# Pairing the last rotated score product on half the array's rows, and moving the query products ahead of the transposes

### What does this kernel compute?

```python
q_lat  = einsum('bhsd,hdr->bhsr', q_nope, wuk)        # 128 latent columns
q_rope = rope(c_q @ w_q_up_rope)                      # 64 columns per head
scores = einsum('bhsr,btr->bhst', q_lat, c_kv) + einsum('bhsd,btd->bhst', q_rope, k_rope[:, 0])
scores = where(causal, scores / sqrt(192), finfo.min)
out_lat = einsum('bhst,btr->bhsr', softmax(scores), c_kv)
out = einsum('bhsr,hdr->bhsd', out_lat, wuv) ... @ w_out
```

### What was edited?

The second rotated product takes 64 partitions only: the high query rows by the low keys (the product of the two low parts is dropped). For row blocks 3 and 1 the query is read from its own half, for blocks 2 and 0 from a new copy `q_more` in the other half, so that blocks 3 and 2, and blocks 1 and 0, use different halves of the array and different banks. These products follow all the others of the head. The bank layout of the scores, the counts of scores and maxima that are waited for, and the order of the ring's uses change with it; query products stand ahead of the transposes on TensorE.

```diff
-SBANK = {3: (0, 0), 2: (1, 0), 1: (2, P), 0: (2, 0)}
+SBANK = {3: (0, 0), 2: (1, 0), 1: (2, 0), 0: (1, 3 * P)}
...
 def ring_uses(n):
...
-    if 0 <= n < N:
-        out += [(t[0], n) for t in TPARTS]
     if 0 <= n + 2 < N:
         out.append(("q", n + 2))
         if n % 2 == 0:
             out.append(("rope", n // 2 + 1))
+    if 0 <= n < N:
+        out += [(t[0], n) for t in TPARTS]
     if 0 <= n + 3 < HEADS:
         out.append(("w", n + 3))
...
+        q_more = sb("q_more", [P, 2, P], F32R)
...
+                    def tile(i):
+                        bk, c0 = SBANK[i]
+                        return ps[:, bk, c0:c0 + P * (i + 1)], slice(P * i, P * i + P), slice(0, P * (i + 1))
+
                     for i in ORDER:
-                        bk, c0 = SBANK[i]
-                        dst = ps[:, bk, c0:c0 + P * (i + 1)]
-                        rows, keys = slice(P * i, P * i + P), slice(0, P * (i + 1))
-                        nc.tensor.matmul(dst, qlat[0][:, h, rows], kvT[0][:, u, keys], start=True, stop=False)
+                        dst, rows, keys = tile(i)
+
+                        nc.tensor.matmul(dst, qlat[0][:, h, rows], kvT[0][:, u, keys], start=i > 0, stop=False)
                         nc.tensor.matmul(dst, qlat[0][:, h, rows], kvT[1][:, u, keys], start=False, stop=False)
                         nc.tensor.matmul(dst, qlat[1][:, h, rows], kvT[0][:, u, keys], start=False, stop=False)
                         nc.tensor.matmul(dst, q_rope[:, h, rows], kr[0][:, u, keys], start=False, stop=False)
-                        last = nc.tensor.matmul(dst, q_rope[:, h, rows], kr[1][:, u, keys], start=False, stop=True)
-                        if i != 1:
+
+                    own, other = slice(64 * h, 64 * h + 64), slice(64 - 64 * h, 128 - 64 * h)
+                    for i in (3, 2, 1, 0):
+                        dst, rows, keys = tile(i)
+                        if i % 2:
+                            last = nc.tensor.matmul(dst, q_rope[own, h, rows], kr[1][own, u, keys], start=False, stop=True)
+                        else:
+                            last = nc.tensor.matmul(dst, q_more[other, i // 2, :], kr[1][other, u, keys], start=False, stop=i == 0)
+                        if i != 2:
                             last.then_inc(scores_ready, 1)
...
                 def step(n):
                     b, l = n // HEADS, n % HEADS
+                    if 0 <= n + 2 < N:
+                        queries(n + 2)
                     if 0 <= n < N:
                         turn_probs(n)
-                    if 0 <= n + 2 < N:
-                        queries(n + 2)
...
-                            act.wait_ge(neg_max, SB * m + (1, 2, 4, 4)[k])
+                            act.wait_ge(neg_max, SB * m + (1, 4, 4, 4)[k])
...
                             r = slice(64 * hh, 64 * hh + 64)
+                            o = slice(64 - 64 * hh, 128 - 64 * hh)
+                            nc.scalar.copy(q_more[o, :, :], r_sum[r, :].rearrange("p (a b c) -> p a b c", a=2, b=2)[:, :, 0, :])
                             nc.scalar.copy(q_rope[r, hh, :], r_sum[r, :]).then_inc(rot_hi, 1)
...
-                        dve.wait_ge(scores_ready, 3 * m + min(k + 1, 3))
+                        dve.wait_ge(scores_ready, 3 * m + (1, 3, 3, 3)[k])
```

### Where does the old version spend its time?

How to read it: one execution, slowest core, us unless ns; L and a number is a source line. 1 busy time by engine, 2 the same in 40 slices (tenths; PEclk the granted TensorE clock), 3 DMA queues, 4 the chain that set the end, 5 groups by cost and what they waited for, 6 DMA issues and landing times. The chain is left out here.

```text
span 2769.6 us, 37975 instructions
## 1 busy us (share of the span) xinstructions
PE 2522.7 (91%) x13656; PEld 2156.6 (78%) x13656; DVE 1844.6 (67%) x3489; ACT 1456.9 (53%) x3196; POOL 661.8 (24%) x388
## 2 busy tenths in 40 slices
PE   7899999999999999999999999999997566657887
PEld 5788888888888888888888888888886454535775
DVE  3566666666666656666566666666665799968887
ACT  3566566556555565556555556556553454543221
POOL 0122112101111121002112101001000566556654
PEclk8999999999999999999999999999999777778999
DMA  5345454444533432353333335433333221112232
GB/s 197 133 151 166 162 172 144 144 135 170 177 111 111 141 122 96 117 191 125 117 120 128 105 101 156 126 107 111 117 111 115 112 87 55 46 58 79 100 106 76
DMA packets 172095, 339.08 MB, mean 122 GB/s; under 512 B 22544, under 2 KB 80144, under 8 KB 168976
## 3 DMA queue, kind: packets, MB, share of 16 engines
q1 hardware_dynamic: 171920, 336.78, 36.2%
HBM read 259.13 MB, written 77.59 MB: 122 GB/s over the span
## 5 line engine op out<-in xcount | busy, mean ns | idle before, releaser
L539 PE MATMUL ps<-wvo,outT 128*128 128x512 f32 x3072 | 735.8, 395 | 6.1 <-DVE cq L783 4.5
L539 PEld LDWEIGHTS ps<-wvo,outT 128*128 128x128 f32 x3072 | 568.4, 188 | 132.5 <-issue 11.8
L617 ACT ACTIVATE prob<-ps,nmax 128x512 f32<-128x512 f32 (+3 forms) x512 | 267.7, 525 | 396.7 <-DVE nmax L759 392.5
L856 POOL TENSOR_TENSOR r_turn<-r_turn,sin 128x512 f32<-128x512 f32 x64 | 82.7, 1292 | 1367.7 <-ACT r_turn L602 1367.7
L803 DVE TENSOR_TENSOR y<-ps,y 128x512 f32<-128x512 f32 x512 | 329.4, 680 | 91.3 <-PE ps L539 90.2
L453 PE MATMUL ps<-cq,wabs 128*128 128x512 f32 x1152 | 299.9, 405 | 4.8 <-DVE wabs L731 4.8
L624 ACT ACTIVATE prob<-prob,rinv 128x512 f32<-128x512 f32 (+3 forms) x512 | 246.1, 552 | 55.6 <-DVE rinv L824 55.6
L553 PEld LDWEIGHTS ps<-pT,kv 128*128 128x128 f32 x1536 | 247.2, 188 | 32.0 <-ACT k_turn L655 4.9
L759 DVE TENSOR_REDUCE nmax<-ps 128x1 f32<-128x512 f32 (+3 forms) x512 | 251.6, 491 | 17.4
L553 PE MATMUL ps<-pT,kv 128*128 128x512 f32 (+3 forms) x1536 | 260.4, 319 | 2.4 <-ACT k_turn L655 2.4
L453 PEld LDWEIGHTS ps<-cq,wabs 128*128 128x128 f32 x1152 | 209.5, 191 | 44.2 <-DVE wabs L731 5.2
(11 more groups left out here) (178 smaller groups left out, 4649.6 us busy)
## 6 DMA issues: line engine op xcount, KB each, us to landing
wvo<-keep_o SPq DMA_DIRECT2D x192, 512.0 KB, 5.0
wabs<-keep_q SPq DMA_DIRECT2D x288, 192.0 KB, 2.5
keep_o<-wvo SPq DMA_DIRECT2D x64, 512.0 KB, 4.4
wv_raw<-wvp SPq DMA_DIRECT2D x16, 1152.0 KB, 7.0
keep_q<-wabs SPq DMA_DIRECT2D x96, 192.0 KB, 2.4
pw_raw<-wdm SPq DMA_DIRECT2D x30, 512.0 KB, 3.9
wq_raw<-wqp SPq DMA_DIRECT2D x32, 256.0 KB, 2.6
y<-x SPq DMA_DIRECT2D x4, 2048.0 KB, 11.2
```

The lines of the kernel that those rows point to most:

```text
L539: last = nc.tensor.matmul(dst, outT[oi][:, p % 2, hh, P * i:P * i + P], wvo[wi][:, hh, SEQ * g:SEQ * g + SEQ], start=(hh == 0 and c == 0), ...
L617: nc.scalar.activation(prob[:, PCOL[i]:PCOL[i] + P * (i + 1)], ps[:, bk, c0:c0 + P * (i + 1)], ACT.Exp, bias=nmax[:, i:i + 1], accum_out=r ...
```

### How long did it take before?

| | before |
|---|---|
| median of 3 runs | 2768.56 us (2766.3 to 2770.86) |
| profiled execution, its own time | 2771.35 us |
| its span | 2769.6 us |
| TensorE busy | 2522.7 us (91%) |
| VectorE busy | 1844.6 us (67%) |
| ScalarE busy | 1456.9 us (53%) |
| GpSimd busy | 661.8 us (24%) |
| mean granted TensorE clock | 0.955 |

### Did it help?

Slower: a run takes 15.6% more time than it did.

| | before | after |
|---|---|---|
| median | 2768.27 us (2766.3 to 2770.86) | 3201.12 us (3189.52 to 3204.64) |
| ratio to before, 95% interval | | 1.1556 (1.1524 to 1.1587) |
| span of the profiled execution | 2769.6 us | 3197.9 us |
| TensorE busy | 2522.7 us | 2673.4 us |
| mean granted TensorE clock | 0.955 | 0.911 |

The kernel is 15.6% slower, 433 us. They are the same 3072 products; their mean has gone from 395 to 432 ns, and the idle time ahead of them from 6.1 to 170.9 us.

The account below looks back on a forecast made before the run. TensorE was taken to set the pace, so any wait there adds time: 2768.6 us, plus 250 us for 63 ring waits less the pairing's gain, plus 80 us for the clock, about 3095 us, between 2970 and 3170.

Parts of the forecast that it names:

- the direction: Whole kernel: slower by over 0.2%, chance 0.93; faster by over 0.2% had 0.06, within 0.2% had 0.01.
- the ring wait: TensorE waits for the rotated queries' bank in every second step, about 4.9 us, or 3.4 us with a projection piece between.
- the price of the slow clock: After each of 63 stalls TensorE's granted clock falls near the 1.2 GHz level: 1.3 us each, 80 us in all.
- the pairing's gain: Last score products as two side-by-side pairs on half the rows: saves at most 0.3 us per step, about 38 us.
- The delayed readers: On ScalarE, the second exponential waits for all four maxima until 1222.0; the rotation copies behind it end at 1225.0.
- the extra ScalarE copies: The added copies on ScalarE were said to fall into its idle time, with no time added for them.

### Why was the prediction wrong: the direction and the ring wait held, the price of the slow clock and the pairing's gain did not?

The prediction was 3095 us, between 2970 and 3170; measured were 3201.12 us. Before the change TensorE sets the pace of the attention steps: it is idle for 21 us of 2070.

**Main cause of the outcome.** TensorE runs into a ring bank that is not yet free, and then runs on a slower clock. In the new order an output or value tile asks for the rotated queries' bank soon after the scores, and the rotation copies of ScalarE that free this bank come 3 us later than before, because the softmax ahead of them starts later. There are 63 such waits, 268.3 us, of 276 us by which TensorE's idle time grew. The same products also keep TensorE busy for 155 us longer. Most of this is the clock: after 59 of the 63 waits the granted clock is 0.50, the 1.2 GHz level, with TensorE fully busy. With products that nobody reads put into the waits the clock stayed at 1.00, the kernel was 110.6 us faster, and its own products took only 29 us more than before, so the slow clock costs about 126 us (an estimate from 155 and 29). Of these 29 us, 11 are a longer score stage (0.09 us in 128 steps). It comes from the order: with the order alone, where no product is on half the array, the stage takes 3.23 us, against 3.12 before and 3.20 with both changes. With the order alone the kernel took 3067.29 us (+297.5), with the pairing alone 3036.26 us (+266.4), with both 3201.12 us (+433).

**The ring wait: right.** The prediction said that TensorE would meet this bank soon after the scores and stand for 4.9 us in a plain step, 3.4 us where a projection piece lies between. Measured: 4.49 us in plain steps, 5.0 to 5.3 in the first batch, 3.1 with a piece between. It put the request for the bank at 1220.1, where its own terms give 1218.98 + 1.4 = 1220.4; added up rightly they give 4.6 us. Its waits came to about 288 us before the gain, and 268.3 were measured. With the rotated product alone moved back behind the transposes the kernel took 3030.66 us, 170 us less.

**The clock: right mechanism, term too small.** The prediction took 1.3 us per wait, 80 us in all, from a window of the tail. Measured was about 126 us, 2.0 us per wait. In one plain step 18 output products took 7.17 us after the wait, against 4.39 us with the wait filled: 2.8 us. The Trainium skill, "TensorE: Matmul & The Clock Gate", Part 1, states that the half rate is the default and that activity releases it. By that rule work in the gap should keep the clock, and the trace agrees, with the clock at 1.00 across the filled stretch. The window itself would have given the size. TensorE is busy for all of its 5 us at a mean clock of 0.55, so 0.45 x 5 = 2.25 us are lost after one idle stretch; the prediction wrote that up to 2 us could be lost and took 1.3 without a reason.

**The pairing's gain: wrong.** The prediction took up to 38 us from running two pairs side by side, and nothing came of it. They do run side by side (starts within 10 ns), but the four products take 0.54 us, not 0.31, and about 0.1 us is lost between the last full product and the first half one. With the order of before, the score stage takes 3.11 us with the pairing and 3.12 without. With the same late products on all 128 rows the kernel was 15 us faster than with the half-array ones. With one pair placed early, the change to half the rows and back is paid within the stage, and the stage took 3.33 us. The Trainium skill, "TensorEngine Tiling (Array Packing)", Key Properties, states that tiles work in parallel and that a change of the tiling mode drains the engine. The trace agrees with the first, and for the second it shows 0.05 to 0.1 us lost at each change.

So the step that failed is the sum's price for the clock, 80 us for a measured 126, and the gain of 38 us that was not there; without these two the terms would have come to 3183 us. The rest, the longer score stage and small waits among it, had no term.

**The delayed readers: seen for one bank only.** The prediction followed the late maxima to the rotation copies and no further, and it said that the extra ScalarE copies fall into idle time. With the pairing alone the long ring wait is gone, and 266 us are lost all the same. The first block of scores is ready only at the end of the stage, and the second exponential waits for all four maxima. So the normalised probabilities come 3.0 us later and the drained projection pieces, behind the new copies too, 3.9 us later. Values and outputs wait up to 4.4 us for those pieces. With all-row products in the same late place it was still +251.7 us, so it is not the half array. With one pair placed early, the old waits for maxima and the same copies it fell to +96.9 us, so at least 155 us come from the late place of the last products, with its wait for all four maxima and its layout of the score banks; how the rest divides between the copies and the later first block is open. In the kernel after, the waits of values and outputs for pieces come to 4.7 us in all. That the ring wait hides them, and that the two losses therefore do not add up to 564 us, fits these numbers but was not tested by itself.

**Not foreseen in the order change.** Moving the transposes next to the scores puts their low parts in front of the maxima on VectorE. With the order alone, where the first block is not held back, the first mask operation began 2.98 us after the scores instead of 1.33. The prediction counted this delay only through the late last products; with both changes the mask begins 3.19 us after the scores, so the two delays overlap and are paid once.

### What carries over to other kernels?

In a ring of shared buffers, moving one use changes who waits for whom five uses later: list for each use the reader that frees it and when, and compare it with the new claimant's time. Holding back the last product of every block to pair them up could save 0.3 us per step of the matrix engine and here saved nothing, and it takes the whole head start of the engines that follow. Where the matrix engine has no slack, price a wait with the slow clock after it: here about 126 us on top of 268 us of waits.

### What did the runs show of the hardware?

- After waits of 3.09 and 4.49 us TensorE ran at 0.50 of the clock while fully busy, for 2.9 to 6.2 us after the waits of 4.49 us. With the order alone this followed 25 of 26 waits of 3.09 us and none of 20 waits of 1.70 us. With useless products in the gap the clock stayed at 1.00, and this added work made the kernel 3.5% faster.
- Two products on separate halves of the rows and in different banks start within 10 ns of each other. A pair of 512 and 384 columns takes 0.33 us with a second pair behind it and 0.43 us with a full product behind it; one after the other on all rows they take 0.40 us. The change to half the rows cost about 0.1 us, the change back 0.05 to 0.1 us.
